# Edge-softmax graph kernel: counts partly by signs on ScalarE, one load of x for nodes and table, 48 gathers moved into layer one, scatters of the last layer regrouped

### What is the reference?

```python
def conv(x, src, dst, edge_attr, Wq, bq, Wk, bk, Wv, bv, We, Ws, bs):
    q, k, v, e = x @ Wq + bq, x @ Wk + bk, x @ Wv + bv, edge_attr @ We
    alpha = jnp.sum(q[dst] * (k[src] + e), axis=-1) / jnp.sqrt(64.0)
    p = jnp.exp(alpha - segment_max(alpha, dst, N)[dst])
    w = p / segment_sum(p, dst, N)[dst]
    return segment_sum((v[src] + e) * w[:, None], dst, N) + x @ Ws + bs

h = x
for i in range(3):
    h = relu(conv(h, src, dst, edge_attr, ...))
    if i < 2: h = layer_norm(h, gamma[i], beta[i])
x = layernorm(x + log_softmax(h))
x = layernorm(x + attention_of_4_heads(x, src, dst))     # with Wo behind it
```

### Which lines change?

The node tiles follow the layout of the table (125 partitions with 400 nodes each, 50 blocks in place of 49), so that one load of 16 rows a partition serves the node passes and, copied by ScalarE, the table. Of every two columns of edges, the second comparison is made by ScalarE as a sign, with weights of a half and a third small product that adds the missing half. The x rows of the last six chunks (48 instructions) are gathered inside layer one. In the last layer the values go to `x0`, six scatters follow each chunk's eight gathers, and the rest comes behind the last gather: 64, then the one gather of the partition ends, then what is left.

```diff
-                    for q in range(HIST):
-                        j = s * HIST + q
-                        tsc(hotA[:, s % 2, q, :], iota_h[:, 0:P], hA[:, j:j + 1], None, ALU.is_equal)
-                        ins = tsc(hotB[:, s % 2, q, :], iota_h[:, :], hB[:, j:j + 1], None, ALU.is_ge)
-                    ins.then_inc(hot_made, 1)
+                    j = s * HIST
+                    tsc(hotA[:, s % 2, 0, :], iota_h[:, 0:P], hA[:, j:j + 1], None, ALU.is_equal)
+                    tsc(hotA[:, s % 2, 1, :], iota_h[:, 0:P], hA[:, j + 1:j + 2], 0.5, ALU.is_equal, ALU.mult)
+                    tsc(hotB[:, s % 2, 0, :], iota_h[:, :], hB[:, j:j + 1], None, ALU.is_ge).then_inc(hot_made, 1)
...
+                for s in range(COLS // HIST):
+                    if s > 1:
+                        act.wait_ge(hot_used, s - 1)
+                    j = s * HIST + 1
+                    nc.scalar.activation(hotB[:, s % 2, 1, :], iota_h[:, :], ACT.Sign, bias=hBneg[:, j:j + 1]).then_inc(signs_made, 1)
...
+                    nc.tensor.matmul(psH[:, 0:MAPB], hotA[:, s % 2, 0, :], hotB[:, s % 2, 0, :], start=first, stop=False)
+                    nc.tensor.matmul(psH[:, 0:MAPB], hotA[:, s % 2, 1, :], hotB[:, s % 2, 1, :], start=False, stop=last)
+                    nc.tensor.matmul(psX[:, 0:1], hotA[:, s % 2, 1, :], ones_c[:, 0:1], start=first, stop=last).then_inc(hot_used, 1)
...
             def node_rows(t, b):
-                lo = b * BLOCK
-                n = TAILP if b == BLOCKS - 1 else P
-                return t[lo:lo + n * C, :].rearrange("(p c) d -> p c d", c=C)
+                return t[0:N, :].rearrange("(a q) d -> a q d", q=MAPB)[:, b * C:(b + 1) * C, :]
...
                 def load_xw(i):
-                    if i > 3:
-                        sp.wait_ge(xw_out[i % 4], 16 * len(XW_PARTS) * (i // 4))
+                    if i >= NXN:
+                        sp.wait_ge(xw_made, i - NXN + 1)
+                        after(sp, n_tr[0], 2 * (i - NXN) + 1)
...
-                        sp.dma_start(XW[lo:hi, i % 4, :, 0:D], v[lo:hi, i * XWB:(i + 1) * XWB, :]).then_inc(xwx_in[i % 4], 16)
+                        sp.dma_start(nx[lo:hi, i % NXN, :, :], v[lo:hi, i * XWB:(i + 1) * XWB, :]).then_inc(xwx_in[i % NXN], 16)
...
                 def xw_columns(i):
...
+                    nc.scalar.copy(XW[0:MAPA, i % XWN, :, 0:D], nx[0:MAPA, i % NXN, :, :])
+                    nc.scalar.copy(XW[0:MAPA, i % XWN, :, D:D + 2], W2[0:MAPA, i * XWB:(i + 1) * XWB, :]).then_inc(xw_made, 1)
...
-                for j in range(COLS):
+                for j in range(COLS - LATE * C):
                     gather_rows(x0[:, j, :], x, dst_i[:, j:j + 1], x0_in)
...
+                def gather_late(g):
+                    for n in range(min(g * 6 // 5, LATE * C), min((g + 1) * 6 // 5, LATE * C)):
+                        gather_rows(x0[:, COLS - LATE * C + n, :], x, late_i[:, n:n + 1], x0_late[n // C])
...
+                def scatter(lo, n):
+                    for t in range(lo, min(lo + n, COLS)):
+                        g = L3 + t // C
+                        if t % C == 0:
+                            after(pool, value_ready, g)
+                        scatter_rows(out, out_i[:, t:t + 1], x0[:, t, :], last_node, out_done.sem(g))
...
-                    for g in range(lo, hi + 3):
-                        if g < hi:
-                            gather(g)
+                    for g in range(lo, hi):
+                        gather(g)
+                        if l == 0:
+                            gather_late(g)
                         if l == 3 and g - 3 >= lo:
-                            scatter(g - 3)
+                            scatter((g - 3 - lo) * OUTC, OUTC)
+                    if l == 3:
+                        scatter((K - 3) * OUTC, REST)
...
                     gather_rows(rf[:, 0:D], acc_d, lead_i[d][:, 0:1], lead_in)
+                    if l == 3:
+                        scatter((K - 3) * OUTC + REST, COLS)
```

More of the change, by code:

```diff
@@ L20 @@
 HEADW = 16
+NXN = 3
+XWN = 3
+LATE = 6
+OUTC = 6
+REST = 64
 NEVER = -1.0e30
@@ L76, in gnn_kernel @@
     MAPA = N // MAPB
-    BLOCK = P * C
-    BLOCKS = -(-N // BLOCK)
-    TAILP = (N - (BLOCKS - 1) * BLOCK) // C
+    BLOCKS = MAPB // C
     NH = D // HEADW
     assert LASTC > 0 and LASTC % C == 0 and N % MAPB == 0 and MAPA < P and MAPB % XWB == 0
-    assert (BLOCKS - 1) * BLOCK + TAILP * C == N and COLS % HIST == 0 and COLS <= MAPB and E % 16 == 0
+    assert XWB == 2 * C and COLS % HIST == 0 and COLS <= MAPB and E % 16 == 0
     xw_d = nc.dram_tensor("x_and_rows", (N, D + 2), F32, kind="Internal").ap()
@@ L127, in gnn_kernel @@
         src_i = sb("src_i", [P, COLS], I32)
+        late_i = sb("late_i", [P, LATE * C], I32)
         out_i = sb("out_i", [P, COLS], I32)
@@ L165, in gnn_kernel @@
         dst_i = bt("dst_i", [P, COLS], I32)
-        nx = bt("nx", [P, 4, C, D])
+        nx = bt("nx", [P, NXN, XWB, D])
         nst = [bt(f"nst{t}", [P, 2 * C]) for t in range(2)]
@@ L171, in gnn_kernel @@
         nsv = [bt(f"nsv{t}", [P, C]) for t in range(2)]
-        XW = bt("XW", [P, 4, XWB, D + 2])
+        XW = bt("XW", [P, XWN, XWB, D + 2])
         W2 = bt("W2", [P, MAPB, 2])
@@ L178, in gnn_kernel @@
         total = bt("total", [P, 1])
-        base = bt("base", [P, 1])
+        base = bt("base", [P, 2])
         lead_f = bt("lead_f", [P, 8])
@@ L203, in gnn_kernel @@
         hB = st("hB", [P, COLS])
+        hBneg = st("hBneg", [P, COLS])
+        ones_c = st("ones_c", [P, 2], BF16)
         iota_f = st("iota_f", [P, MAPB])
@@ L280, in gnn_kernel @@
         prefix_in, prefix_made, map_made = sem("prefix_in"), sem("prefix_made"), sem("map_made")
-        xwx_in, xw_made, xw_out = [sem(f"xwx_in{i}") for i in range(4)], sem("xw_made"), [sem(f"xw_out{i}") for i in range(4)]
+        xwx_in, xw_made, xw_out = [sem(f"xwx_in{i}") for i in range(NXN)], sem("xw_made"), [sem(f"xw_out{i}") for i in range(XWN)]
         split_made, bias_in, bias_mm, w_centred, w_made, w_scaled = (
@@ L289, in gnn_kernel @@
         n_w, n_lw, n_scale, n_coef = (sem(s) for s in ("n_w", "n_lw", "n_scale", "n_coef"))
-        nx_in = [sem(f"nx_in{i}") for i in range(4)]
+        x0_late = [sem(f"x0_late{i}") for i in range(LATE)]
+        xw_zero, shift_in, signs_made, third_zero = (sem(s) for s in ("xw_zero", "shift_in", "signs_made", "third_zero"))
         n_in, n_xin, n_fin = landing("n_in", 2), landing("n_xin", 2), landing("n_fin", 2)
@@ L353, in node_rows @@
         def node_rows(t, b):
-            lo = b * BLOCK
-            n = TAILP if b == BLOCKS - 1 else P
-            return t[lo:lo + n * C, :].rearrange("(p c) d -> p c d", c=C)
+            return t[0:N, :].rearrange("(a q) d -> a q d", q=MAPB)[:, b * C:(b + 1) * C, :]
         def node_parts(b):
-            return ((0, 96), (96, TAILP)) if b == BLOCKS - 1 else ((0, P),)
+            return XW_PARTS
         def n_landed(eng, landing_, b):
@@ L399, in _ @@
                 sp.dma_start(src_i[P - 1:P, 0:LASTC], src[(P - 1) * COLS:E].rearrange("(p j) -> p j", p=1)).then_inc(src_in, 16)
[L402 to L405, removed]
                 def store_nodes(b, t):
@@ L423, in store_xw @@
                     for lo, hi in XW_PARTS:
-                        sp.dma_start(v[lo:hi, i * XWB:(i + 1) * XWB, :], XW[lo:hi, i % 4, :, :]).then_inc(xw_out[i % 4], 16)
-                for i in range(3):
+                        sp.dma_start(v[lo:hi, i * XWB:(i + 1) * XWB, :], XW[lo:hi, i % XWN, :, :]).then_inc(xw_out[i % XWN], 16)
+                sp.wait_ge(xw_zero, 1)
+                for i in range(NXN):
                     load_xw(i)
-                for b in range(4):
-                    load_nodes(b)
                 sp.wait_ge(split_made, 1)
@@ L433, in _ @@
                 for i in range(NSTEPS):
[L434 to L439, removed]
+                    if i % 2 == 0 and i // 2 < XWS:
+                        store_xw(i // 2)
+                        if 0 < i and i // 2 + NXN - 1 < XWS:
+                            load_xw(i // 2 + NXN - 1)
                     for t in range(2):
@@ L502, in _ @@
                     load_edges(g)
+                sp.wait_ge(third_zero, 1)
                 for b in range(2):
@@ L579, in gather @@
                             gather_rows(packed_rows(g)[:, s * D:(s + 1) * D], rows[l], index[:, j + c:j + c + 1], gathered.sem(g))
[L581 to L585, removed]
+                def gather_late(g):
[7 more added lines that the diff above has]
+                        scatter_rows(out, out_i[:, t:t + 1], x0[:, t, :], last_node, out_done.sem(g))
                 pool.wait_ge(src_in, 48)
-                for b in range(4):
-                    pool.wait_ge(xw_out[b], 16 * len(XW_PARTS) * len(range(b, XWS, 4)))
+                for b in range(XWN):
+                    pool.wait_ge(xw_out[b], 16 * len(XW_PARTS) * len(range(b, XWS, XWN)))
                 for l in range(4):
@@ L624, in _ @@
```

(72 more changed lines are left out.)

### What did one profiled run look like?

The page is one execution under the profiler, slowest core; times in us unless marked ns, Lnnn a source line. Parts: engine busy times, 40 slices in busy tenths (PEclk is TensorE's granted clock), DMA queues, the critical chain, the costliest instruction groups (busy, mean ns, idle before and its releaser), DMA issues. The chain is left out here.

```text
span 3386.5 us, 45261 instructions
## 1 busy us (share of the span) xinstructions
PE 2093.8 (62%) x11023; PEld 1586.9 (47%) x11023; DVE 2724.2 (80%) x8406; ACT 1811.7 (53%) x6175; POOL 2298.3 (68%) x2371
## 2 busy tenths in 40 slices
PE   6646786788888477777756666763544444444442
PEld 1125565666666366666635555552433333333331
DVE  8976796999999788888869999996877767667775
ACT  0015686888888578888848888885111111111111
POOL 7776777766666277777457666652777777777774
PEclk8867897988888688888878888886666666666665
DMA  3149954555555355655534333431111111111110
GB/s 63 25 105 267 249 179 135 158 154 153 154 154 149 98 166 176 180 175 174 155 84 114 111 110 110 111 104 50 52 46 46 49 49 47 46 46 46 46 43 18
DMA packets 413499, 372.13 MB, mean 110 GB/s; under 512 B 259419, under 2 KB 265807, under 8 KB 413237
## 3 DMA queue, kind: packets, MB, share of 16 engines
q1 hardware_dynamic: 335501, 295.73, 28.9%
q0 software_dynamic: 75520, 73.10, 10.1%
q10 hardware_dynamic: 2216, 0.42, 0.1%
HBM read 206.51 MB, written 167.29 MB: 110 GB/s over the span
## 5 line engine op out<-in xcount | busy, mean ns | idle before, releaser
L554 POOL DMA_INDIRECT T<-rows,rowL x784 | 749.2, 956 | 251.1 <-issue 233.4
L554 POOL DMA_INDIRECT T<-x_and_rows,src_i x392 | 379.2, 967 | 184.8 <-issue 117.7
L554 POOL DMA_INDIRECT T<-rows,rowF x392 | 372.3, 950 | 186.0 <-issue 109.3
L554 POOL DMA_INDIRECT x<-in_x,dst_i x392 | 398.7, 1017 | 137.3 <-issue 133.0
L557 POOL DMA_INDIRECT out<-yout,out_i x392 | 389.1, 992 | 133.9 <-issue 118.5
L742 PE MATMUL psKV<-wkv,fT 128*128 128x128 f32 x2352 | 389.1, 316 | 0.0
L1306 DVE SCALAR_TENSOR_TENSOR XS<-XS,cont,V 128x64 f32<-128x64 f32 x1173 | 335.4, 286 | 40.5 <-DVE acc L1343 0.2
L742 PEld LDWEIGHTS psKV<-wkv,fT 128*128 128x128 f32 x2352 | 328.8, 216 | 82.1 <-issue 82.1
L1343 DVE SCALAR_TENSOR_TENSOR acc<-acc,ex,prod 128x64 f32<-128x64 f32 x1173 | 335.8, 286 | 36.9
L727 PE MATMUL psQ<-wq,xT 128*128 128x128 f32 x1568 | 319.1, 368 | 7.9 <-ACT xT L924 7.9
L727 PEld LDWEIGHTS psQ<-wq,xT 128*128 128x128 f32 x1568 | 280.5, 268 | 58.1 <-issue 48.9
(11 more groups left out here) (297 smaller groups left out, 5561.9 us busy)
## 6 DMA issues: line engine op xcount, KB each, us to landing
acc_rows<-acc SPq DMA_DIRECT2D x196, 256.0 KB, 2.5
rows<-yout SPq DMA_DIRECT2D x147, 256.0 KB, 2.1
V<-rows SPq DMA_DIRECT2D x147, 256.0 KB, 3.2
rows<-nval SPq DMA_DIRECT2D x96, 256.0 KB, 2.7
S<-rows SPq DMA_DIRECT2D x96, 256.0 KB, 3.9
T<-in_edge_attr SPq DMA_DIRECT2D x81, 256.0 KB
T<-in_edge_attr SPq DMA_DIRECT2D x66, 224.0 KB
T<-rows,rowL POOLq DMA_INDIRECT x784
```

The costliest lines, as they stand in the source:

```text
L554: nc.gpsimd.indirect_dma_start(tile, None, table, bass.IndirectOffsetOnAxis(index, 0)).then_inc(semaphore, 16)
```

### How long did it take before?

| | us |
|---|---|
| median of 3 runs | 3395.15 (3384.15 to 3411.99) |
| the profiled execution's time | 3388.29 |
| its span | 3386.5 |
| busy: PE / VectorE / ScalarE / POOL | 2093.8 / 2724.2 / 1811.7 / 2298.3 |
| chain of waits that ended last: POOL / issue | 21% / 7% |
| VectorE's wait for the x rows ahead of layer one | 11.7 |

### What was predicted before the run?

The prediction took POOL, with its 392 gathers of x (536 us), to be the bound ahead of layer one, and full in the last layer. Its terms, -66 + 8 - 28 = -86 us, gave 3309 us, range 3260 to 3360.

### Faster or slower?

Faster: a run takes 2.4% less time than it did.

The changed kernel takes 3312.12 us (median of 4 runs, 3308.28 to 3313.18) against 3400.05 us before (4 runs, 3384.15 to 3411.99) on the same chip: a ratio of 0.9763, 95% interval 0.9729 to 0.9797. The profiled executions stand 75.3 us apart by their spans (3386.5 and 3311.2 us); the four times of the kernel before spread over 28 us and the profiled one, 3388.29 us, was among the faster, so the traces account for 75 of the 88 us between the medians.

What follows compares the result with a forecast made beforehand.

Steps and rivals of the forecast that it cites:

- -66 us ahead of layer one: Ahead of layer one: moving 48 of POOL's 392 x gathers, 1.37 us each, takes 66 us from its path.
- +8 in layer one: Layer one: the 48 late gathers need 61 us of POOL's 67 us left idle, within 41 chunks; charged 8 us.
- -28 at the end: Last layer's end: held-back scatters, 1.33 us each, fill POOL's waits from 3344 to 3378.5 us; 28 of 34 us.
- The step that the passes would come in too: Ahead of layer one: node passes must and should end earlier, through shorter counting and dropping one of two x reads.
- The counting: Ahead of the passes: with three VectorE operations, not four, a step takes about 0.72 us against 0.88, 30 us less.
- That the DMA engines slowed the passes: Middle of the node passes: DMA share 1.09, VectorE busy 24 of 40 us; dropping one x read moves towards 76 of 80.
- barely fitting: Node passes: the copies added to ScalarE fit, barely; no size in us given.
- The forecast rival: Passes stay DMA-bound, layer one's gathers take 1.37 us (+33 us), end gains nothing: 3430 us; slower by over 1%: 0.05.

### Why was the prediction right?

The forecast was 3309 us, from -66 us ahead of layer one, +8 in layer one and -28 at the end. Measured were 3312.12 us and, between the traces, -68, +12 and -19.3. Every term went the way it was forecast; the last one was sized wrongly. That the total came within 3 us is partly luck: the traces differ by 75 us, not by the forecast's 86, but the forecast counted from a median of 3395.15 us, 7 us above the execution that was profiled.

**The main cause: 48 gathers of x left POOL's queue ahead of layer one, and the two passes over all nodes, which layer one also waits for, came in by as much, so that its start could follow.** Layer one's first product moved from 558.6 to 490.6 us, 68.0 of the 75.3 us between the traces. Putting only the 48 gathers back ahead of layer one cost 57 us of the kernel (3368.76 us; 53 between the traces), with the passes as short as in the changed kernel. Yet the same move alone, in the kernel before, gave 3390.36 us, a ratio of 0.9975 (0.9946 to 1.0004): POOL then stood 50.5 us in one wait for passes that still ended at 532 us. Two paths of nearly equal length led to layer one (VectorE waited 11.7 us for the x rows at the end of the passes), and the start came forward only when both were shortened.

**The step that the passes would come in too** was right, with hardly any margin left. They wrote their last value at 463.7 us in place of 529.8, and the last x gather of those ahead of layer one starts at 469.8 us. In the runs where the passes ended clearly last, the first product came 26.2 to 27.6 us after their last value; where the gathers did, 20.7 us after the last gather's start. In the changed kernel it is 26.9 and 20.8 us: by these marks both paths now end within about a microsecond, although VectorE still waits 5.2 us for x rows behind its own node work (11.7 before). Of the 66 us by which the passes ended earlier, 32.4 lie in the earlier table of rows (finished at 162.5 us, 194.9 before) and 33.4 in the shorter passes (257.0 us from first to last value, 290.4 before). Each half is needed: with the counting that makes the table done by VectorE alone the kernel took 3333.12 us, with x read twice 3339.76 us, against 3312.12.

**The counting** was forecast at 0.72 us a step of two columns in place of 0.88, and 30 us less. The step came out shorter, 0.656 us, although one sign of 128 x 400 on ScalarE takes 628 ns. The changed kernel's group of signs from 60 to 140 us, and one row of the timeline of the run with the 48 gathers put back:

```profile
L855 ACT ACTIVATE hotB<-iota_h,hBneg 128x400 bf16<-128x400 f16 x122 | 76.6, 628 | 3.7
...
100.16 1.15 ACT L856 ACTIVATE hotB<-iota_h,hBneg 128x400 bf16<-128x400 f16 x2 [0.17 <-PE psX L642]
```

ScalarE looks full in the first row, but the second shows two signs in 1.15 us and then a wait of 0.17 us for TensorE's last product of a step. In that run ScalarE waited 10.3 us in this way between 60 and 140 us, and yet the same 122 steps were made. So ScalarE's own rate was not the limit there: the masks have two buffers, and by the code a sign can start only when TensorE has done the products of the step before last. That this round of two buffers sets the step in the changed kernel too is the likely reading, not a tested one. But the signs began only at 25.2 us, while VectorE was ready at 15: ScalarE first issues the loads of the weights and waits for them, and VectorE stood 10.6 us for the first product. Of 196 steps x 0.22 = 43 us, 32 were left. The Trainium skill, "ScalarE: Activation LUTs", section "What ACT_TABLE_LOAD costs", gives about 280 ns + 0.833 ns a column for an activation with a bias per partition: 613 ns as an estimate for 400 columns. The trace's 628 ns agrees.

**That the DMA engines slowed the passes** was borne out by reading x twice again: the DMA share went back from 0.73 to 1.04, and the passes from 257 to 282 us. The remaining 8 us to the 290 us of before stayed open; TensorE's granted clock over the passes averaged 0.84 before (240 to 530 us), 0.87 with x read twice (210 to 490) and 0.90 after the change (210 to 460). What the second read costs isn't its bytes alone. From 280 to 320 us the engines were full with it at 238 GB/s; without it they moved 221 GB/s at 73%. The added transfers go in pieces of 256 bytes. The Trainium skill, "DMA: Bandwidth & Descriptors", section "Specifications", names 512 bytes as the least transfer for full rate; at 256 bytes these two windows agree with it, and no run here tries another size. The price in ScalarE, whose copies of x for the table the forecast called barely fitting, was real as well: it is busy for 35.8 of 40 us now, beside VectorE with 35.5. That these two set the passes' pace now is likely, but no run made either faster.

**Layer one** was charged 8 us for 48 x 1.27 us of gathers that had to fit 67 us of POOL's waiting. They nearly did: that waiting fell to 13.8 us. Layer one grew by 12.0 us. With the late gathers put back ahead of it, it was 5.4 us shorter; the other 6.6 us stayed, so they come from something else in the change. One node block more (50) in the third pass, which runs inside layer one, and two strided transfers a block are candidates; neither was tried alone. The cost of the late gathers also hangs on how far POOL is ahead: moved alone in the kernel before, with POOL three chunks ahead when layer one began, they made it 1.6 us longer.

**The last layer** was forecast to give 28 of the 34 us between the end of the next-to-last chunk's scatters (3344 us) and the last scatter (3378.5), by filling them with scatters held back. The mechanism held: with the order of the scatters as before, the changed kernel took 3330.14 us, 18.0 more, and its last layer the 1043.0 us of before. The size was off because those 34 us were taken for waiting. In them POOL also issued the last chunk's eight scatters and one gather, 9 x 1.29 = 11.6 us of work that only moves. What could be gained were two waits, 11.5 and 11.7 us, and a shorter one of 2.8 us ahead of them. From this 26 us come off 2.0 us of a new wait for the landed scatters and 392 x 0.01 = 4 us, since a scatter's busy time rose from 992 to 1002 ns (991 with the order as before); the measured gain is 19.3 us.

**The forecast rival,** strided node blocks that keep the passes bound by DMA and gathers in layer one at the setup's pace (3430 us), did not come: the DMA share in the passes is 0.73, and layer one's gathers took 967 ns of busy time as before.

### What carries over to other kernels?

Before work is taken off the engine that a stage waits for, look at what would end next. Here two engines' paths reached the same gate within 12 us of each other; cutting the gathers' path alone by 71 us (last x gather at 466.7 in place of 537.9 us) gave nothing that could be told from zero, cutting both brought the next stage 68 us forward. And when a stretch at the end of a chain looks like waiting, subtract the work in it that is only moved: what can be gained is the idle time alone.

### What did the runs show of the hardware?

- What an indirect gather of 128 rows of 256 bytes costs POOL does not follow from the DMA engines' share alone. From 60 to 140 us, with that share near 0.1, its busy time was 945 ns beside the counting by VectorE alone and 1012 ns beside the counting with ScalarE's signs (971 in the kernel before), each with 0.30 us of issue: 1.25 and 1.32 us. The 48 gathers alone behind the passes (468.6 to 527.6 us, share 0.26) took 1.26 us each, and the 344 beside the counting and the passes 1.35 us on average. What makes the difference in the counting stayed open.
- TensorE's granted clock in the counting, from 80 to 160 us, averaged 0.81 in the kernel before. It changed there between 0.50 (1.2 GHz) and 1.00 (2.4 GHz); the rows show two stretches of before, and one with the counting by VectorE alone, where it was 1.00 over those 80 us (columns: us, busy us (instructions) of TensorE's products, its weight loads, VectorE, ScalarE and POOL, granted clock, DMA share, GB/s):

```profile
60.00:80.00 20.00, 17.42 (x43) 2.86 (x44) 18.29 (x86) 0.00 (x0) 15.29 (x16) 0.50 0.12 27
90.00:120.00 30.00, 17.80 (x70) 3.87 (x68) 30.00 (x140) 0.00 (x0) 22.94 (x24) 1.00 0.11 26
...
90.00:120.00 30.00, 18.46 (x73) 4.08 (x72) 30.00 (x146) 0.00 (x0) 22.69 (x25) 1.00 0.14 27
```

By TensorE's products, two a step, a step took 0.93 us at 0.50 and 0.86 us at 1.00 in the kernel before, some 0.07 us more at the lower clock. With VectorE alone in the changed kernel it took 0.82 us, with the same two products; there VectorE's operations also stand in another order. That run had its table at 187.6 us in place of 194.9, so some 7 of the 32 us by which the table came earlier may be due to the clock and this order, and not to the signs. What decides the level stayed open.
